# A two-layer decoder on one core: earlier transposes of X, a longer query lag, paced first loads and filler matmuls

### What is the reference?

```python
# x (4, 256, 256); ctx (4, 256, 64)
# layer 0
q, k, v = x @ Wq + bq, x @ Wk + bk, x @ Wv + bv      # 16 query heads, 4 key/value heads of 128
q, k = rope(q), rope(k)
wei = softmax(mask(q @ k.T * scale))                 # causal, 256 x 256 per head and sequence
x = layernorm(x + (wei @ v) @ Wo + bo)
x = layernorm(x + cross_attention(x, ctx, ctx))      # 32 query heads, 8 key/value heads of 8
x = layernorm(x + experts(x))                        # 32 routed experts of 96, 6 per token, and a shared one of 192
# layer 1
q, gate, k, v = split(x @ w_qkv.T)                   # the same head sizes; q and k are normalised, then rope
x = layernorm(x + ((softmax(mask(q @ k.T / sqrt(128))) @ v) * sigmoid(gate)) @ w_o.T)
x = layernorm(x + graph_attention(ctx, x))           # a learned 256 x 256 adjacency
x = layernorm(x + fwht(silu(x @ W1.T) * (x @ W3.T)) @ W2.T)
```

### What was edited?

In both attention stages the prologue runs only the steps that project (`NU`), and the last query steps of the first batch move behind the first heads. X of batch b+1 is transposed one head earlier (for batch 1 ahead of the first scores, into bank `b_y`). In the gated stage queries lag four steps with a fourth `q_rot` buffer, and the normalisation of the previous stage's last batches moves to later steps. The first stage's weight loads wait for earlier ones, and the rope table is split in two loads; one weight split moves on the vector engine. Filler matmuls are added at the ends and beginnings of stages and between early cross-attention items. The semaphores of a stage are cleared inside a later stage by GpSimd, with no barrier of their own. In the dense stage the normalisation of batches 0 and 1 moves from inside the loop to behind it, and a table load moves behind `high_x`.

```diff
-    QLAG = 3
+    QLAG = 4 if gated else 3
-    NSTEP = NU + QLAG
+    NSTEP = NQ + QLAG
...
-        return [(b, k) for k in range(NSTEP) if k * PROJ_HEADS // NSTEP == r]
+        steps = [(b, k) for k in range(NSTEP) if k * PROJ_HEADS // NSTEP == r]
+        return steps + [(0, NU + n)] if NU + n < NSTEP else steps
     def early(n):
-        return [(b, k) for b, k in steps_at(n)[:1] if k]
+        return steps_at(n)[:1] if n else []
     def x_at(n):
-        return [b for b, k in steps_at(n) if k == 0]
+        return [b for b, k in steps_at(n + 1) if k == 0]
-        q_rot = sb("q_rot", [P, 3, 512])
+        q_rot = sb("q_rot", [P, QLAG, 512])
+        b_x = lambda b: b_y if b == 1 else b_turn
                 def turn(b):
-                    if b >= 1:
+                    if b >= 2:
                         pe.wait_ge(qT_ready, NQ * b)
...
                 if not gated:
-                    keep_busy(pe, cm, b_y, 9)
-                for k in range(NSTEP):
+                    keep_busy(pe, cm, b_y, 14)
+                if gated:
+                    keep_busy(pe, cm, b_pT, 5)
+                for k in range(NU):
+                    if not gated and k == 2:
+                        keep_busy(pe, cm, b_pT, 4)
                     project(0, k)
...
+                turn(1)
                 for n in range(NH + LAG + 3):
...
+                keep_busy(pe, cm, b_pT, 3 if gated else 6)
--- GpSimd, end of the prologue of layer 1's attention, and in the experts' stage
+                    clear_ended(nc, cm)
--- vector engine of attention
-                    if not gated and k in w.late:
-                        w.low(dve, w.late[k])
-                    if gated and k in (1, 3):
+                    if not gated and k in w.late_low:
+                        w.low(dve, w.late_low[k])
+                    if gated and k in (4, 6):
--- cross attention, TensorE
+                    if item == ("queries", 0, 1):
+                        keep_busy(pe, cm, acc, 3)
+                    elif kind == "maxima" and u < 2:
+                        keep_busy(pe, cm, acc, 2 - u)
+                pe.wait_ge(outT_ready, 2 * NUNIT)
+                keep_busy(pe, cm, acc, 18)
--- experts, TensorE: keep_busy 5 at the beginning, 6 at the end
--- dense
                 turn_x(pe, X, xbank, ident, x_turned, 0)
+                keep_busy(pe, cm, bank[4], 9)
...
-                act.preload_act_table_set("natural_log_exp_and_others")
                 high_x(act, xbank, xh, x_turned, xh_ready, 0)
+                act.preload_act_table_set("natural_log_exp_and_others")
...
-                    if n == SCALE:
-                        for b in range(2):
-                            ln.rstd(act, b)
                 act.preload_act_table_set("natural_log_exp_and_others")
+                for b in range(2):
+                    ln.rstd(act, b)
                 un.keep(act, 1)
...
-                    if n == SCALE:
-                        for b in range(2):
-                            ln.scale(dve, b, X)
+                for b in range(2):
+                    ln.scale(dve, b, X)
--- between the stages
-def release_semaphores(nc, cm):
-    nc.clear_and_free_semaphores(cm.stage_sems)
-    nc.all_engine_barrier()
+def end_stage(cm):
+    cm.ended_sems += cm.stage_sems
     cm.stage_sems = []
+def clear_ended(nc, cm):
+    nc.clear_and_free_semaphores(cm.ended_sems)
+    cm.ended_sems = []
--- loads of the first stage
+            AHEAD = {1: 4, 2: 0, 3: 1, 5: 2}
                 for g in (4, 0, 1, 2, 3, 5):
+                    if g in AHEAD:
+                        sp.wait_ge(w0_loaded[AHEAD[g]], 16)
                     sp.dma_start(wqkv0[:, :, 512 * g:512 * (g + 1)], src).then_inc(w0_loaded[g], 16)
                     if g == 4:
-                        sp.dma_start(rope[:, :, :, :], A["c_rope0"].rearrange("s (i p) d -> p s i d", p=P))\
-                          .then_inc(rope_loaded, 16)
+                        sp.dma_start(rope[:, 2:4], rope_rows[:, 2:4]).then_inc(rope_loaded[1], 16)
+                    if g == 0:
+                        sp.dma_start(rope[:, 0:2], rope_rows[:, 0:2]).then_inc(rope_loaded[0], 16)
+                sp.wait_ge(w0_loaded[3], 16)
                 sp.dma_start(cm.maskb[:, :], A["c_maskb"]).then_inc(w0.mask_loaded, 16)
                 sp.dma_start(X[:, TPB:NT, :], xs[:, TPB:NT, :]).then_inc(x_loaded[1], 16)
+                sp.wait_ge(w0_loaded[5], 16)
                 sp.dma_start(wo0, A["L0_attn_Wo"].rearrange("(h d) n -> d h n", d=HD)).then_inc(wo0_loaded, 16)
```

More of the change, by code:

```diff
@@ L270, in turn @@
                         for i in range(TPB):
-                            m = pe.transpose(b_turn[:, kc * T + i * P:kc * T + (i + 1) * P],
+                            m = pe.transpose(b_x(b)[:, kc * T + i * P:kc * T + (i + 1) * P],
                                              X[:, TPB * b + i, kc * P:(kc + 1) * P], ident[:, :])
@@ L301, in project @@
                         for s in range(4):
-                            m = pe.transpose(b_turn[:, s * P:(s + 1) * P], q_rot[:, a % 3, s * P:(s + 1) * P],
+                            m = pe.transpose(b_turn[:, s * P:(s + 1) * P], q_rot[:, a % QLAG, s * P:(s + 1) * P],
                                              ident[:, :])
@@ L419, in high_part @@
                     act.wait_ge(x_turned, b + 1)
-                    act.activation(xh[:, :, :].rearrange("p k t -> p (k t)"), b_turn[:, :], ACT.Copy)\
+                    act.activation(xh[:, :, :].rearrange("p k t -> p (k t)"), b_x(b)[:, :], ACT.Copy)\
                        .then_inc(xh_ready, 1)
@@ L425, in project @@
                         act.wait_ge(xl_ready, b + 1)
-                        act.activation(xT[:, :, :].rearrange("p k t -> p (k t)"), b_turn[:, :], ACT.Copy)\
+                        act.activation(xT[:, :, :].rearrange("p k t -> p (k t)"), b_x(b)[:, :], ACT.Copy)\
                            .then_inc(xT_ready, 1)
@@ L501, in _ @@
                         act.sem_inc(proj_read[u % 2], 1)
-                    if gated and k in (3, 5):
-                        ln_moe.rstd(act, (k - 3) // 2)
+                    if gated and k in (6, 8):
+                        ln_moe.rstd(act, (k - 6) // 2)
                     if gated and k == NQ:
@@ L509, in _ @@
                         act.activation(first, first, ACT.Tanh, scale=0.5).then_inc(gate_ready, m)
-                    if gated and k == NQ + 2:
-                        act.preload_act_table_set("natural_log_exp_and_others")
+                if gated:
+                    act.preload_act_table_set("natural_log_exp_and_others")
+                high_part(1)
                 for n in range(NH + LAG + 6):
@@ L555, in low_part @@
                     dve.wait_ge(xh_ready, b + 1)
-                    dve.tensor_tensor(xl[:, :, :].rearrange("p k t -> p (k t)"), b_turn[:, :],
+                    dve.tensor_tensor(xl[:, :, :].rearrange("p k t -> p (k t)"), b_x(b)[:, :],
                                       xh[:, :, :].bitcast(F32).rearrange("p k t -> p (k t)"), ALU.subtract)\
@@ L573, in project @@
                             x = b_proj[u % 2][:, :]
-                            if a == 0:
-                                dve.wait_ge(w.rope_loaded, 16)
+                            if k in (0, TPB) and b == 0:
+                                dve.wait_ge(w.rope_loaded[qk], 16)
                             if b >= 1:
@@ L657, in _ @@
                     w.start_vector(dve)
-                for k in range(NSTEP):
+                for k in range(NU):
                     project(0, k)
-                    if not gated and k in w.late:
-                        w.low(dve, w.late[k])
-                    if gated and k in (1, 3):
-                        z = (k - 1) // 2
+                    if not gated and k in w.late_low:
+                        w.low(dve, w.late_low[k])
+                    if gated and k in (4, 6):
+                        z = (k - 4) // 2
                         ln_moe.sums(dve, z, bank[z][:, :].rearrange("p (i c) -> p i c", i=TPB), X, vown, moe_read, None)
-                    if gated and k in (5, 7):
-                        ln_moe.scale(dve, (k - 5) // 2, X)
+                    if gated and k in (8, 10):
+                        ln_moe.scale(dve, (k - 8) // 2, X)
                 for n in range(NH + LAG + 6):
@@ L696, in _ @@
                         maxima(n)
-                    for b in x_at(n):
+                    for b in [1] if n == 0 else x_at(n):
                         low_part(b)
@@ L729, in rope @@
                     pool.wait_ge(rope_ready, a + 1)
-                    if a >= 3:
-                        pool.wait_ge(q_turned, a - 2)
-                    q = q_rot[:, a % 3, :]
+                    if a >= QLAG:
+                        pool.wait_ge(q_turned, a - QLAG + 1)
+                    q = q_rot[:, a % QLAG, :]
                     if gated:
@@ L1380, in _ @@
                     turn_x(pe, X, bank, ident, x_turned, ht)
```

(17 more changed lines are left out.)

### Where does the old version spend its time?

One profiled execution on the slowest core, in us unless ns is written; L12 is line 12 of the kernel. 1 busy time (PEld: TensorE's weight loads), 2 busy tenths in 40 slices (PEclk: granted clock), 3 DMA queues, 4 the chain that ended last, 5 costly groups with the idle time before them and its releaser, 6 DMA issues. The chain is left out here.

```text
span 1130.3 us, 16871 instructions
## 1 busy us (share of the span) xinstructions
PE 1035.0 (92%) x5355; PEld 810.6 (72%) x5355; DVE 684.8 (61%) x1757; ACT 525.9 (47%) x1372; POOL 502.0 (44%) x586
## 2 busy tenths in 40 slices
PE   7899999999799987899999997879998998988995
PEld 4588888878554434677777775667887887877784
DVE  5664847542578855678777466665277277284425
ACT  2355554566276763222222333654565555554324
POOL 3362534433111002366776864677187187293000
PEclk8999999999689988999999998989999999999998
DMA  9000000000610002433342202000000003000001
GB/s 306 12 1 1 1 2 1 1 1 1 222 70 1 1 1 60 123 98 99 99 117 63 68 1 76 1 1 1 1 1 1 1 1 113 3 1 1 1 1 37
DMA packets 37775, 44.94 MB, mean 40 GB/s; under 512 B 20045, under 2 KB 31501, under 8 KB 36921
## 3 DMA queue, kind: packets, MB, share of 16 engines
q1 hardware_dynamic: 37688, 43.88, 12.9%
HBM read 42.69 MB, written 1.18 MB: 39 GB/s over the span
## 5 line engine op out<-in xcount | busy, mean ns | idle before, releaser
L755 POOL TENSOR_SCALAR L_prob<-L_prob,L_rinv 128x128 f32<-128x128 f32 (+1 forms) x256 | 115.1, 462 | 181.0 <-DVE L_rinv L642 180.9
L636 DVE CUSTOM_DVE_ANT_0 psum<-psum,maskb 128x128 f32<-128x128 f32 (+1 forms) x256 | 87.0, 381 | 136.3 <-PE psum L340 131.1
L480 ACT ACTIVATE L_prob<-psum,L_nmx 128x128 f32<-128x128 f32 (+1 forms) x256 | 104.9, 419 | 30.4 <-DVE L_nmx L636 30.3
L287 PE MATMUL psum<-w_hi,L_xh 128*128 128x512 f32 x192 | 92.7, 483 | 20.9 <-DVEq L594 8.0
L1151 ACT ACTIVATE M_silu<-psum 128x512 f32<-128x512 f32 x52 | 31.1, 598 | 160.2 <-PE psum L1122 160.2
L1170 POOL TENSOR_TENSOR M_silu_w<-M_silu,M_spread 128x512 f32<-128x512 f32 x48 | 66.5, 1387 | 65.1 <-issue 34.1
L526 ACT ACTIVATE L_probT<-psum 128x384 f32<-128x384 f32 x128 | 62.3, 487 | 55.9 <-PE psum L350 53.5
L750 POOL TENSOR_TENSOR L_q_rot<-L_t_cos,L_t_sin 128x512 f32<-128x512 f32 x40 | 51.2, 1281 | 76.3 <-DVEq L612 76.3
L986 ACT ACTIVATE X_probT<-psum 128x512 f32<-128x512 f32 x128 | 68.2, 603 | 35.9 <-PE psum L949 35.6
L1000 DVE TENSOR_REDUCE X_mx<-psum 128x4 f32<-128x1024 f32 x64 | 75.8, 1218 | 12.1 <-PE psum L945 12.1
L360 PE MATMUL psum<-L_probT,L_V 128*128 128x256 f32 x256 | 77.2, 384 | 3.3 <-DVE L_outT L706 3.1
(11 more groups left out here) (321 smaller groups left out, 2753.5 us busy)
## 6 DMA issues: line engine op xcount, KB each, us to landing
M_spread<-comb_rows SPq DMA_DIRECT2D x16, 384.0 KB, 3.7
wA<-in_L_attn_w_qkv SPq DMA_DIRECT2D x4, 1280.0 KB, 11.1
M_spread<-comb_rows SPq DMA_DIRECT2D x16, 256.0 KB, 5.6
raw_g<-in_L_ffn_wg SPq DMA_DIRECT2D x16, 192.0 KB, 3.3
raw_u<-in_L_ffn_wu SPq DMA_DIRECT2D x16, 192.0 KB, 3.9
raw_d<-in_L_ffn_wd SPq DMA_DIRECT2D x8, 384.0 KB, 5.8
ffn_raw<-in_L_ffn_W SPq DMA_DIRECT2D x3, 1024.0 KB, 8.3
wA<-in_L_attn_Wq SPq DMA_DIRECT2D x4, 512.0 KB, 10.0
```

The lines of the kernel that those rows point to most:

```text
L287: m = pe.matmul(b_proj[u % 2][:, :], x[:, kc, i * P:(i + 1) * P], ww, start=(kc == 0 and z == 0), stop=(kc == KC - 1 and z == 2 and (gated ...
L480: m = act.activation(prob[:, n % NPROB, c0:c1], b_score[n % 2][:, c0:c1], ACT.Exp, bias=nmx[:, n % 4, i:i + 1], scale=-1.0, accum_out=rsum ...
L636: m = dve.tensor_tensor_reduce(ps[:, c0:c1], ps[:, c0:c1], maskb[:, 0:c1 - c0], 1.0, 3e38, ALU.add, ALU.min, nmx[:, n % 4, i:i + 1])
L755: m = pool.tensor_scalar(prob[:, n % NPROB, c0:c1], prob[:, n % NPROB, c0:c1], rinv[:, n % 4, i:i + 1], 1.0, ALU.mult, ALU.mult)
```

### How long did it take before?

| | busy in us | share of the span |
|---|---|---|
| PE (TensorE matmul) | 1035.0 | 92% |
| DVE | 684.8 | 61% |
| ACT | 525.9 | 47% |
| POOL | 502.0 | 44% |

### Faster or slower?

New time over old: 0.9685, so faster.

The kernel takes 1094.91 us (median of 4 runs, 1093.3 to 1098.13) against 1130.35 us before (1127.35 to 1138.01): a ratio of 0.9685, 95% interval 0.9643 to 0.9726. The profiled span fell from 1130.3 to 1091.5 us, by 38.8 us.

What follows compares the result with a forecast made beforehand. The prediction took TensorE to bound the heads of both attention stages, with gains only at stage edges. Its terms summed to about 29 us, taken as 26 us, giving 1107 us, with a range of 1094 to 1121 us.

Steps and rivals of the forecast that it cites:

- The start: At the program's start, paced loads take away most of ScalarE's 5.27 us weight wait and the slow stretch behind: 6 us.
- its hand-over: In layer 0, the same hand-over as at layer 1's first scores keeps its clock and gives 2 us.
- Cross attention: In cross attention, fillers keep the clock up and halve TensorE-set low stretches, 7 us; the barrier left out gives 1 us.
- The change only shifts work in the heads: In the heads of both attention stages TensorE is the bound, so the change only shifts work there; no gain.
- Layer 1's first scores: At layer 1's first scores, waits of 2.66 and 1.52 us go behind the scores, with the slow clock after: 6 us.
- The experts' stage and what follows: Around the experts' stage, an estimated gain of 3 us.
- The dense stage: Dense stage: 3 us from its first idle and slow stretch; 1 us at its end, 3.50 us wait against longer tail.
- The way to the other side: At stage edges the clock falls despite fillers; fillers and moved steps queue ahead of real work: 1135 us; slower, chance 0.03.

### Why the forecast of about 1107 us held, and which of its terms were mis-sized

The main cause of the gain is the new order of work in the two attention stages: put alone into the old kernel it gave a ratio of 0.986, 15.8 us (12 to 20 with its interval). The fillers come second. Taking every added filler out of the changed kernel left a ratio of 0.9768, 26.2 us, so they bring 9.4 us on top of the rest; alone in the old kernel they gave 0.9935, 7.3 us. What neither is, the paced loads, the barriers left out and the dense stage, makes the remaining 10.4 us (26.2 less 15.8). The intervals of these ratios are up to 5 us to either side, so the split is rough. The traces of the two kernels between which the 10.4 us lie differ by 7.1 us in the dense stage, 2.0 at the start, 1.0 at the barrier before layer 1 and 1.0 in layer 1's heads; these parts are read from traces, not tried one by one.

The forecast was a gain of about 26 us from several edges of stages, with 29 us as the plain sum. The gain was 35.6 us (3.15% of 1130.35), and the time of 1094.91 us lies 0.9 us inside the lower end of the range. That no single edge made it was right, and so were cross attention and the dense stage as places. That the total came out near was in part luck: the pacing was worth far less than its term, and layer 1's heads and the way to them far more.

- **The start, forecast at 6 us for paced loads.** The stage's beginning did get 7.0 us shorter, up to layer 0's first turned probabilities, which includes the 2 us forecast for its hand-over, but not by that mechanism. With the waits between the loads taken out of the changed kernel, it lost 0.8 us there, and 1.1 to 1.6 us against three other traces with these waits. The forecast took ScalarE's wait until 13.53 us in one trace as the price of sharing the DMA engines. With the very same loads, two other kernels had the weights at 10.68 and 11.07 us. Nor were the fillers needed: without them the part took 49.60 us, at 1.00 throughout. The old kernel with fillers alone ran it in 52.6 us instead of 56.9, but its weights also came 2.5 us earlier. In the old kernel's trace the late weights left TensorE idle for 4.37 us, and the level of 0.50 followed; how much of the 7.0 us is that chance and how much the new order is not shown.

- **Cross attention, forecast at 7 us and 1 for the barrier.** It gave 9.7 us between the two traces, and the mechanism was the forecast one. The level of 0.50 over its first units was what cost time there: with fillers alone the stretch up to the first product with the values fell from 29.9 to 24.9 us, and without them it stayed at 28.7. Behind that point, the clock wandered from kernel to kernel. The remaining stretch took 111.4 us with the change and 115.5 before, but 118.5 us in a kernel that differed from the changed one only in the waits of the first loads. All eight traces together are safer. With the fillers the whole stage took 135.7, 138.5, 140.3, 140.8 and 144.3 us, and without them 145.4, 148.8 and 149.4: on average 8.0 us less. The changed kernel's trace is the shortest of the five.

- **"The change only shifts work in the heads", forecast at nothing.** This step failed. The heads of layer 1 from the first gates of batch 1 on got 5.4 us shorter and those of layer 0 1.3 us. PE was said to bound them because it was 95% to 99% busy, but in the heads of batches 1 and 2 of layer 1 it waited 7.9 us for GpSimd's rotated queries. In the new order these waits are gone; others grew, so that TensorE's waits there fell from 9.8 to 6.5 us in all. The fourth step of lag is not needed for that: with three steps in the new order those waits stayed away, and from the first scores on the stage was 6.1 us shorter still. Nor is the early X: with X transposed one head later again the waits stayed away as well. That kernel gave half of the gain back, as busy time at a granted clock of 0.98. Both kernels keep the new spread of the steps over the heads (14 or 13 steps instead of 15), which is the likely cause; it was not tried alone, nor were the two edits undone together, so the cause stays open.

- **Layer 1's first scores, forecast at 6 us.** Of the two waits meant to go behind the scores, that of 2.66 us stood ahead of them and did go (next point). From the first scores to the first gates of batch 1 only 1.1 us were gained. The 1.52 us, a wait for X, and the slow stretch behind it were to go too, and this failed. X was transposed early, but its high part waits on ScalarE, in the changed kernel's timeline, behind two table loads and two long activations:

```profile
703.38 1.28 ACT L513 ACT_TABLE_LOAD   x1
704.67 1.91 ACT L517 ACTIVATE L_gateT<-L_gateT 128x2048 f32<-128x2048 f32 x1
...
706.97 1.90 ACT L517 ACTIVATE L_gateT<-L_gateT 128x2048 f32<-128x2048 f32 x1
708.88 1.28 ACT L519 ACT_TABLE_LOAD   x1
710.18 0.60 ACT L428 ACTIVATE L_xh<-psum 128x512 fp32r<-128x512 f32 x1
```

  These activations stood there before the change too, behind the same projections. TensorE now reaches them sooner and waits 5.90 us in one piece, and then it runs at the lower level, 0.56 over the next 6 us. With the new order alone the wait is 5.91 us as well. A wait that had looked like an X's was ScalarE's all along.

- **The experts' stage and what follows, forecast at 3 us.** The experts gave 0.5 us, but the stretch from their end to the first scores of layer 1 gave 8.1 us (53.95 to 45.81). 6.0 us of it came with the new order alone. TensorE's waits of 2.66 us before the last queries and of 2.38 us behind a normalisation on the vector engine left this path, and with the latter went the 3 us behind it at a granted clock of 0.50. Leaving out the barrier gave 1.0 us (TensorE's wait there fell from 2.42 to 1.44 us) and the fillers 1.1 us. With the 1.1 us of the point above, 9.2 us were gained from the experts' end to batch 1's first gates, against the 9 us of both terms: the sum fits, the places do not.

- **The dense stage, forecast at 4 us.** It gave 5.6 us up to the last product. The fillers have no part in that: without them it took 75.00 us instead of 75.61, and alone in the old kernel they made it 1.8 us longer. Up to the stage's first product it is 0.9 us. Most of the rest is the wait near the end, which the forecast set off against a longer tail and put at 1 us: the tail behind did not grow (10.35 to 10.07 us), though two normalisations moved there. In the old kernel they made ScalarE load tables again and again in the middle of the loop:

```profile
1109.77 1.28 ACT L1987 ACT_TABLE_LOAD   x1
...
1111.29 1.28 ACT L1989 ACT_TABLE_LOAD   x1
...
1112.58 0.20 ACT L1989 ACTIVATE D_ln_rs<-D_ln_lv 128x2 f32<-128x2 f32 x1
...
1112.80 1.28 ACT L1151 ACT_TABLE_LOAD   x1
1114.10 0.60 ACT L1151 ACTIVATE D_silu<-psum 128x512 f32<-128x512 f32 x1
```

  and TensorE waited its 3.50 us for the product behind that `D_silu`. In the new one they use a table that is loaded once, in time in which ScalarE had waited for TensorE anyway:

```profile
1078.77 1.28 ACT L1920 ACT_TABLE_LOAD   x1
1080.07 0.21 ACT L2006 ACTIVATE D_ln_lv<-D_ln_ve 128x2 f32<-128x2 f32 x1
...
1081.86 1.08 ACT L1179 ACTIVATE D_yT<-psum 128x512 f32<-128x512 f32 x2 [1.02 <-PE psum L1148]
```

- **The way to the other side**, a clock that falls in spite of the fillers, with crowding, came about in the changed kernel's trace at one stage edge, layer 1's first heads. At the stages' beginnings the level held there; in three other kernels with the same fillers it fell for some us in cross attention's first stretch too (0.87 to 0.93, 1.5 to 2.8 us longer). The Trainium skill, "TensorE: Matmul & The Clock Gate", section "What's actually happening", says that the throttled state is the default and that activity releases it. The rows agree in part. Without fillers the first stretch of cross attention, with TensorE busy for 20.6 of 28.7 us, ran at 0.61, and with them, busy for 22.0 of 24.3 us, at 1.00. But in the next 15.7 us without fillers TensorE was busy throughout, and the mean was still 0.62: a busy stretch does not show its level.

### What carries over to other kernels?

A stage in which the main engine is 95% busy still has waits: list them by releaser before calling it bound, because a new order can take them out. Price a wait by the instruction that truly ends it, over several traces if it is a DMA's, and follow the chain one engine further, or the wait only changes its name. Fillers paid where the main engine's own work followed at the lower clock (cross attention, 8 us over eight traces) and brought nothing at the start and in the dense stage; they do not replace the removal of a wait. Compare a stage over every trace that has the same code for it before crediting an edit with a few us.

### What did the runs show of the hardware?

The granted clock of a stretch varies between kernels whose code for it is the same. The later part of cross attention ran at 0.95, 0.91 and 0.88 in 111.39, 114.96 and 118.45 us (the change, three steps of lag, loads not paced). That is as much as most of the effects looked for here, so stage lengths were compared instead of whole spans wherever a clock could be told apart. Executions of one kernel differ as well: the old one had spans of 1125.7 to 1133.0 us at mean granted clocks of 0.961 to 0.948.

A switch of ScalarE's table cost 1.28 us and nothing more that the timeline shows: a load at 1111.29 us was followed by the next activation at 1112.58. The Trainium skill, "ScalarE: Activation LUTs", section "What ACT_TABLE_LOAD costs", gives about 1.28 us for the load, which agrees, and 1.38 us more for draining, which does not show here; the measurement decides.

Landing times of the first loads scatter too: the second weight group was ready for ScalarE at 13.53, 10.68 and 11.07 us in three kernels with the same loads, and between 10.03 and 10.52 us in the four with paced ones.
